# Edge sums of a graph network: weighting per head on GpSimd, running sums on VectorE, all groups written out straight

**Profile.** One profiled execution on the slowest core, in us unless ns is written; L12 is line 12 of the kernel. 1 busy time (PEld: TensorE's weight loads), 2 busy tenths in 40 slices (PEclk: granted clock), 3 DMA queues, 4 the chain that ended last, 5 costly groups with the idle time before them and its releaser, 6 DMA issues. The chain is left out here.

```text
span 8472.8 us, 104715 instructions
## 1 busy us (share of the span) xinstructions
PE 5301.0 (63%) x26204; PEld 4208.6 (50%) x26204; DVE 4879.7 (58%) x12539; ACT 3709.4 (44%) x7706; POOL 4196.1 (50%) x3512
## 2 busy tenths in 40 slices
PE   0892088888889899999799227201800383185077
PEld 0782066666667688888677126101700252053055
DVE  6101377777777677777511666146407794485398
ACT  0352277777777455555422026101500484364233
POOL 1757686666663566666567013630070224402677
PEclk9996599999999999999888568655955696597588
DMA  4674576666665455555455477658865785696586
GB/s 67 200 242 150 190 220 214 211 213 214 214 218 191 177 198 187 198 188 196 148 194 196 148 261 296 207 165 265 306 212 187 279 325 186 229 339 231 191 321 243
DMA packets 709059, 1824.75 MB, mean 215 GB/s; under 512 B 154860, under 2 KB 340466, under 8 KB 708430
## 3 DMA queue, kind: packets, MB, share of 16 engines
q1 hardware_dynamic: 532030, 1556.51, 51.9%
q0 software_dynamic: 126016, 255.86, 10.7%
q10 hardware_dynamic: 50768, 9.83, 0.9%
HBM read 945.66 MB, written 884.01 MB: 216 GB/s over the span
## 5 line engine op out<-in xcount | busy, mean ns | idle before, releaser
L1832 PE MATMUL second_ps_h<-w,second_t 128*128 128x256 f32 x3136 | 714.4, 381 | 13.8 <-ACT second_t L1894 6.7
L1523 POOL DMA_INDIRECT first_got<-sums,first_xw_in x392 | 418.1, 1067 | 450.3 <-PE first_ps_t L1549 332.6
L1832 PEld LDWEIGHTS second_ps_h<-w,second_t 128*128 128x128 f32 x3136 | 583.5, 191 | 89.2 <-issue 8.9
L1111 DVE SCALAR_TENSOR_TENSOR sum_run<-sum_run,not_first_d,sum_rows 128x256 f32<-128x256 f32 x588 | 284.9, 484 | 353.1 <-ACT sum_rows L1072 282.1
L1595 PE MATMUL first_ps_h<-wa,first_at 128*128 128x264 f32 x1568 | 403.4, 415 | 122.7 <-DVE first_x_in L1708 100.5
L1125 PE MATMUL sum_carry<-sum_run,carry_mat_d 128*128 128x256 f32 x6 | 3.7, 715 | 742.8 <-DVEq L1114 742.8
L1584 PE MATMUL first_ps_h<-w,first_zt 128*128 128x256 f32 x1568 | 453.4, 412 | 0.0
L1803 POOL TENSOR_TENSOR second_x<-second_h3a_out,b_all 128x1024 f32<-128x1024 f32 x98 | 232.2, 2370 | 406.1 <-DVE second_x L1943 393.7
L1029 POOL DMA_INDIRECT sum_rows<-h3b,loc x196 | 188.1, 960 | 484.1 <-DVEq L1082 424.7
L1595 PEld LDWEIGHTS first_ps_h<-wa,first_at 128*128 128x128 f32 x1568 | 312.4, 204 | 192.1 <-DVE first_x_in L1708 52.1
L1832 PE MATMUL second_ps_h<-wp,second_tp 128*128 128x256 f32 x1568 | 363.5, 385 | 42.4 <-DVE second_h3a_out L1921 36.8
(11 more groups left out here) (445 smaller groups left out, 16808.2 us busy)
## 6 DMA issues: line engine op xcount, KB each, us to landing
sums<-sum_run SPq DMA_DIRECT2D x112, 896.0 KB, 3.9
x<-first_x_out SPq DMA_DIRECT2D x196, 512.0 KB, 6.5
first_xw_in<-xw SPq DMA_DIRECT2D x98, 528.0 KB, 4.2
h2a<-first_h2a_out SPq DMA_DIRECT2D x98, 528.0 KB, 7.4
h2b<-first_h2b_out SPq DMA_DIRECT2D x98, 528.0 KB, 5.5
project_x<-in_x SPq DMA_DIRECT2D x98, 512.0 KB
xw<-project_rows SPq DMA_DIRECT2D x98, 512.0 KB, 3.1
first_x_in<-in_x SPq DMA_DIRECT2D x98, 512.0 KB, 5.7
```

The lines of the kernel that those rows point to most:

```text
L1111: st.then(nc.vector.scalar_tensor_tensor(run[:, s, j, :], prev, t["not_first"][:, bass.ds(g * GE + j, 1)], rows[:, u, j, 0:D], ALU.mult, A ...
L1523: nc.gpsimd.indirect_dma_start(out=got[:, b, j, :], out_offset=None, in_=sums[:, :], in_offset=bass.IndirectOffsetOnAxis(ap=xw_in[:, b, j, ...
L1832: last = nc.tensor.matmul(buf[:, j // 2, (j % 2) * D:(j % 2 + 1) * D], v[:, c, j * P:(j + 1) * P], w[:, c, :], start=c == 0, stop=c == 1)
```

**Old kernel.**

- Median of three runs: 8470.33 us (8450.1 to 8496.19)
- The profiled execution: 8474.61 us, span 8472.8 us
- PE busy: 5301.0 us, 63%
- VectorE (DVE) busy: 4879.7 us, 58%
- GpSimd (POOL) busy: 4196.1 us, 50%
- ScalarE (ACT) busy: 3709.4 us, 44%

**Reference program.**

```python
# layer 1, 8 heads of 32; layer 2 twice, 4 heads of 64
msg = ft[src] * a[:, :, None]
rst = jax.ops.segment_sum(msg, dst, num_segments=N)
...
out = jax.ops.segment_sum(w[:, :, None] * h[src], dst, num_segments=n_nodes)
...
# layers 0 and 3 (the latter twice): one weight per edge
msg = h[row] * norm[:, None]
out = jax.ops.segment_sum(msg, col, num_segments=n)
```

**Patch.** The per-head multiply moves from VectorE to GpSimd and signals VectorE through the semaphore that ScalarE uses in the other calls. The loops of all six calls are written out straight. VectorE's adds of a group stand one step after the group's weighting. SyncE loads two groups ahead in its program and stores group g two steps later; the number of buffers is as before. The diff, cut to its core:

```diff
+                def weigh(pool, g):
+                    u = g % ahead
+                    pool.wait_ge(landed[u], per_group * (g // ahead + 1))
+                    nc.gpsimd.tensor_tensor(
+                        rows[:, u, :, :].rearrange("p j (h c) -> p j h c", h=heads),
+                        rows[:, u, :, :].rearrange("p j (h c) -> p j h c", h=heads),
+                        weights_of[:, :, g * GE:(g + 1) * GE].rearrange("p h j -> p j h")[:, :, :, None].broadcast_to([P, GE, heads, D // heads]),
+                        ALU.mult).then_inc(scaled, 1)
...
+                    for tau in range(taus):
+                        if tau < EG and index is not None:
+                            gather(tau)
+                        if tau < EG and heads:
+                            weigh(pool, tau)
...
-                    in_slots(sp, EG, ([(load, 0)] if index is None else []) + [(store, 4)], ahead)
+                    if index is None:
+                        for g in range(2):
+                            load(g)
+                    for tau in range(taus):
+                        if tau + 2 < EG and index is None:
+                            load(tau + 2)
+                        if 0 <= tau - 2 < EG:
+                            store(tau - 2)
...
-                        if heads:
-                            dve.wait_ge(landed[u], per_group * (k + 1))
-                            st.then(nc.vector.tensor_tensor(
-                                rows[:, u, :, :].rearrange("p j (h c) -> p j h c", h=heads),
-                                rows[:, u, :, :].rearrange("p j (h c) -> p j h c", h=heads),
-                                weights_of[:, :, bass.ds(g * GE, GE)].rearrange("p h j -> p j h")[:, :, :, None].broadcast_to([P, GE, heads, D // heads]),
-                                ALU.mult))
-                        else:
-                            dve.wait_ge(scaled, g + 1)
...
+                    def add_up(g):
+                        u, s = g % ahead, g % 2
+                        dve.wait_ge(scaled, g + 1)
+                        if g >= 2:
+                            dve.wait_ge(stored[s], 16 * (g // 2))
                         for j in range(GE):
                             prev = run[:, s, j - 1, :] if j else run[:, 1 - s, GE - 1, :]
                             st.then(nc.vector.scalar_tensor_tensor(
-                                run[:, s, j, :], prev, t["not_first"][:, bass.ds(g * GE + j, 1)],
+                                run[:, s, j, :], prev, t["not_first"][:, g * GE + j:g * GE + j + 1],
                                 rows[:, u, j, 0:D], ALU.mult, ALU.add))
                         dve.sem_inc(run_full, 1)
                         dve.sem_inc(rows_free, 1)
 
-                    in_slots(dve, EG, [(add_up, 0)] if factor_col is None else [(factor, 0), (add_up, 1)], ahead)
+                    for tau in range(taus):
+                        if tau < EG and factor_col is not None:
+                            factor(tau)
+                        if 0 <= tau - 1 < EG:
+                            add_up(tau - 1)
```

More of the change, by code:

```diff
@@ L1012, in sum_edges, with by_edge @@
                 lead_in, lead_stored = ph.gather_sem("lead_in"), ph.gather_sem("lead_stored")
-                sums_v = sums[0:EP, :].rearrange("(p t) c -> p t c", p=P)
+                per_group = 16 * GE if index is not None else 16
                 half = EG // 2
-                def turn(k, u):
-                    return 2 * k + u // 2
+                taus = EG + 4
                 block = ph.block()
+                def by_edge(array):
+                    return array.rearrange("(p t) c -> p t c", p=P)
@@ L1021, in _, with gather @@
                 @block.gpsimd
                 def _(pool):
[L1023 to L1031, removed]
+                    def gather(g):
+                        u = g % ahead
+                        if g >= ahead:
+                            pool.wait_ge(rows_free, g - ahead + 1)
+                        for j in range(GE):
+                            c = g * GE + j
+                            nc.gpsimd.indirect_dma_start(
+                                out=rows[:, u, j, :], out_offset=None, in_=source,
+                                in_offset=bass.IndirectOffsetOnAxis(ap=index[:, c:c + 1], axis=0)).then_inc(landed[u], 16)
@@ L1045, in _ @@
                 def _(sp):
[L1046 to L1053, removed]
-                        sp.wait_ge(run_full, g + 1)
-                        sp.dma_start(sums_v[:, bass.ds(g * GE, GE), :], run[:, s, :, :]).then_inc(stored[s], 16)
@@ L1057, in _, with load, store @@
-                    in_slots(sp, EG, ([(load, 0)] if index is None else []) + [(store, 4)], ahead)
+                    def load(g):
+                        u = g % ahead
+                        if g >= ahead:
+                            sp.wait_ge(rows_free, g - ahead + 1)
+                        sp.dma_start(rows[:, u, :, :], by_edge(source)[:, g * GE:(g + 1) * GE, :]).then_inc(landed[u], 16)
+                    def store(g):
+                        s = g % 2
+                        sp.wait_ge(run_full, g + 1)
+                        sp.dma_start(by_edge(sums[0:EP, :])[:, g * GE:(g + 1) * GE, :], run[:, s, :, :]).then_inc(stored[s], 16)
@@ L1058, in _ @@
+                    if index is None:
[6 more added lines that the diff above has]
+                            store(tau - 2)
                     for s in range(2):
                         sp.wait_ge(stored[s], 16 * half)
-                per_group = 16 * GE if index is not None else 16
@@ L1063, in sum_edges @@
[L1063 to L1078, removed]
+                @block.scalar
@@ new lines, in _, with scale @@
+                def _(act):
+                    def scale(g):
+                        u = g % ahead
+                        act.wait_ge(landed[u], per_group * (g // ahead + 1))
+                        if factor_col is not None:
+                            act.wait_ge(factored, g + 1)
+                        for j in range(GE):
+                            last = nc.scalar.activation(rows[:, u, j, 0:D], rows[:, u, j, 0:D], ACT.Copy,
+                                                        scale=(weights_of[:, g * GE + j:g * GE + j + 1] if factor_col is None
+                                                               else factors[:, g % 2, j:j + 1]))
+                        last.then_inc(scaled, 1)
+                    for tau in range(taus):
+                        if tau < EG and not heads:
+                            scale(tau)
@@ L1080, in _ @@
                 @block.vector
                 def _(dve):
[L1082 to L1087, removed]
-                        dve.wait_ge(landed[u], per_group * (k + 1))
-                        if later(k, g):
-                            dve.wait_ge(scaled, g - 1)
-                        nc.vector.tensor_tensor(factors[:, u % 2, :], rows[:, u, :, factor_col],
-                                                weights_of[:, bass.ds(g * GE, GE)], ALU.mult).then_inc(factored, 1)
@@ L1094, in add_up @@
-                    def add_up(k, u):
-                        g, s = ahead * k + u, u % 2
-                        st = Steps(dve, chain, 1 + g * (GE + (1 if heads else 0)))
-                        if heads:
-                            dve.wait_ge(landed[u], per_group * (k + 1))
-                            st.then(nc.vector.tensor_tensor(
-                                rows[:, u, :, :].rearrange("p j (h c) -> p j h c", h=heads),
-                                rows[:, u, :, :].rearrange("p j (h c) -> p j h c", h=heads),
-                                weights_of[:, :, bass.ds(g * GE, GE)].rearrange("p h j -> p j h")[:, :, :, None].broadcast_to([P, GE, heads, D // heads]),
-                                ALU.mult))
-                        else:
-                            dve.wait_ge(scaled, g + 1)
-                        if reused(turn(k, u)):
-                            dve.wait_ge(stored[s], 16 * turn(k, u))
+                    st = Steps(dve, chain)
@@ new lines, in _, with factor @@
+                    st.then(nc.vector.memset(run[:, 1, GE - 1, :], 0.0))
+                    def factor(g):
+                        u = g % ahead
+                        dve.wait_ge(landed[u], per_group * (g // ahead + 1))
+                        if g >= 2:
+                            dve.wait_ge(scaled, g - 1)
+                        nc.vector.tensor_tensor(factors[:, g % 2, :], rows[:, u, :, factor_col],
+                                                weights_of[:, g * GE:(g + 1) * GE], ALU.mult).then_inc(factored, 1)
```

**Effect.** The edit hardly moved the run time (+0.39%).

The changed kernel takes 8510.61 us (median of 20 runs, 8485.67 to 8540.84), the kernel before 8475.33 us (20 runs, 8450.1 to 8496.19). The ratio is 1.0039, with a 95% interval of 1.0026 to 1.0051: slower by some 35 us, well clear of noise, and less than a third of what was forecast.

The account below looks back on a forecast made before the run. VectorE alone was taken to set the pace in head stages. Weighting (3.6 to 4.1 us) plus adds (4.26 to 4.6) made about 8.3 us a group instead of 6.79, 126 us more over 84 groups: 8595 us, range 8520 to 8690.

Parts of the forecast that it names:

- all else in the program: Outside the head stages: index stages no change; the 126 us more came only from the 84 head-stage groups.
- exclude one another: Head stages: GpSimd's weighting multiply and VectorE's two-input adds do not run side by side, about 8.3 us a group.
- The term of 1.5 us a group: Head stages: weighting plus adds take about 8.3 us a group instead of 6.79, over 84 groups 126 us more.
- The multiply was sized at 4.1 us: Head stages: GpSimd's weighting of 1792 elements, estimated by size from about 2.4 us for 1024.
- The adds were carried over at 4.26 to 4.6 us for seven: Head stages: VectorE's seven chained adds a group, 4.26 us before, were put at 4.26 to 4.6 us.
- let multiply and adds simply alternate: Head stages: 3.6 to 4.1 us for the weighting plus 4.26 to 4.6 for the adds, about 8.3 us a group.
- The index stages were put at no change: Three index stages, GpSimd fullest at 188.12 of 250 us with 196 fetches: straight code leaves the fetches as they are.
- The rival in the forecast: Head stages: adds and multiply overlap, transfers bind at 5.7 us, 1.1 us a group saved, about 8380 us; faster 0.08.

**Why the prediction was right in its direction and wrong in its size.**

The forecast was slower by 126 us, at 8595 us with a range of 8520 to 8690; measured was slower by 35 us, at 8510.61 us. The 35 us are a balance. In the profiled executions the three head stages (those with a weight per head) grew by 62.4 us and the three index stages (those that fetch rows by index) by 9.7, while the first pass over all nodes shrank by 40.0. Two steps of the forecast failed: its sum for a group of seven columns in a head stage (weighting plus adds, 1.5 us more than before), which sized both of its terms too large and left out a wait; and all else in the program, which it put at no change.

**One of the two causes of the slowdown was named rightly.** GpSimd's multiply and VectorE's running adds exclude one another, so the multiply was moved off VectorE without freeing VectorE. In the kernel after, seven adds take 3.61 us alone and 7.42 us with multiplies upon them; one add can last 3414 ns instead of 485. With the adds' second operand taken from PSUM, so that they read one SBUF input, no add was longer than 483 ns and a head stage fell from 230 us to about 193, below the 210 of the kernel before. Against straight code with the multiply on VectorE (8423.07 us), the move alone costs some 80 to 88 us.

**The other cause was not in the forecast, and the direction needed it.** VectorE now waits for stores of finished sums. With four buffers of sums in place of two, and the exclusion left as it is, the head stages took 208 to 210 us, no more than before, and the one execution took 8448.83 us, below every run of the kernel before beside it (8465.2 to 8488.66). So the exclusion by itself does not make a head stage longer than before, as the forecast had it: it uses up what straight code gains there (210 to 201 us). That the measured time went the way that was forecast was in this part luck.

**The term of 1.5 us a group was too large.** The head stages grew by 62.4 us, 0.74 us for each of 84 groups. Three things were off in it.
- The multiply was sized at 4.1 us by scaling GpSimd's instruction of 1024 elements. It took 3.38 us at the median in the first head stage, 1.9 ns an element against 2.3 for the instruction that it was scaled from (2.35 us at the median): the multiply has another form of operands, a weight repeated over 32 or 64 elements.
- The adds were carried over at 4.26 to 4.6 us for seven. In straight code they take 3.61 us, because the gap between dependent adds shrinks from 0.15 to about 0.04 us. The forecast read "straight" only for the index stages and never for VectorE's chain, though in the kernel before the four groups ahead of the loop already took 3.61 us. Straight code alone took a head stage from 210 to 201 us.
- The forecast let multiply and adds simply alternate. In fact one multiply in two ran for the most part while VectorE waited some 4 us for a store of sums. In the first head stage this wait came to 51.6 us, against 3.1 before and 18.4 in straight code with the multiply on VectorE: from the end of a group's adds to the need for its buffer, VectorE had two multiplies and seven adds to do before (8.3 us, an estimate from their 2.02 and 4.26), but has only seven adds now (3.6 us), and a store of sums takes some 7.6 us at the median to land. Four buffers of sums took a head stage from 230 to about 209 us. So the stage has two limits that partly cover each other: 193 us without the exclusion, 209 without the wait, 230 with both. A kernel without either was not run.

**The index stages were put at no change.** They took 9.7 us more in all. This came with straight code, also when the multiply was on VectorE (280.0 to 281.2 us a stage against 277.5 to 278.0), and did not come when only ScalarE's loop in the first of them was straight (278.9). What exactly stretches the fetches (188.12 to 190.46 us busy for 196) stays open.

**What took the time out of the range was not in the forecast at all.** The first pass over all nodes, untouched by the change, became 40 us shorter. In the kernel before, ScalarE stood still there once a loop turn, 12 times and 55.5 us in all, while instruction packets came (71 in 1300 us). After the change there are 12 packets and no such wait. Writing out nothing but ScalarE's loop in the stage before it took the kernel before from 8476.18 to 8441.86 us; putting that one loop back into the changed kernel brought the stops back and the time to 8552.86 us, a ratio of 1.0099 (1.0072 to 1.0125). So the two edits show that ScalarE's code in that earlier stage sets the stops. Without this side effect the change would have cost some 77 us, inside the forecast range, but by a wait that the forecast did not have and terms that were too large. That it is the place of the later loop in ScalarE's code is argued, not shown: from the packets, and because both edits move that code and do nothing else to the pass. The Trainium skill, Runtime: NRT & Kernel Launch, section "Instruction fetch mechanics", says that a taken branch whose target is not in the current window of fetched code forces a fetch before execution goes on; the stop once a loop turn, 4.6 us on average, agrees with it. Why the same loop then runs without stops in the changed kernel, no run here shows.

**The rival in the forecast**, adds and multiply side by side with transfers binding at 5.7 us a group and a time near 8380 us, did not happen: the DMA share fell from 0.82 to 0.68 in the head stage. (0.82 of the 6.79 us of a group is 5.6, so its 5.7 was slightly high.) Even with the exclusion taken away (adds reading one SBUF input) a head stage took about 193 us, 17 less than before or 0.6 us a group, not the 1.1 us that the forecast gave this case: VectorE then waited for a store of sums, 25 times in the 28 groups of the first head stage.

**What to carry to other kernels.**

Before moving a two-input elementwise operation from VectorE to GpSimd, look in the trace for a GpSimd instruction that overlaps VectorE instructions with two SBUF inputs, and see whether these stretch; if they do, expect the move to free little. Here even with four buffers of sums, so that no store was waited for, a head stage took 209 us, against 201 with the multiply left on VectorE; only VectorE's other operand from PSUM brought it lower, to 193. When one engine gets faster, check the shortest ring of buffers behind it: a store that just fitted becomes a wait. And compare the stages that a change does not touch, with the instruction packets beside them, before crediting the change with the whole difference.

**What the runs showed of the hardware that was not expected.**

- Rewriting one engine's loop shifted a later loop's cost by 32 to 47 us (first pass 1768.5 to 1736.4, and 1728.5 to 1775.5) with no difference in the work; the trace shows it as ScalarE idle on "issue" and 71 against 12 instruction packets.
- GpSimd's multiply of 1792 elements with a weight repeated over 32 or 64 of them took 3.24 to 3.30 us where nothing disturbed it (the run whose adds read one SBUF input), 1.8 ns an element, while its adds of 1024 elements in the last stage of the kernel before took 2.35 us at the median (2.33 to 2.64), 2.3 ns an element.
- Dependent VectorE adds follow each other at 0.15 us in the looped code, with a register instruction of 57 ns between them, and at about 0.04 us in straight code, without one.
- A VectorE add with two SBUF inputs that meets a GpSimd multiply is held up by it (1.38 and 3.40 us instead of 0.485, both ending 0.28 us after the multiply), and VectorE instructions with one input in PSUM are not (89 inside GpSimd adds, none over 1.23 us).
